# The first units of an attention and feed-forward kernel: new orders on four engines, tokens loaded ahead of the low-rank rows, the rows' split on GpSimd

## What was changed

- SyncE loads all four token tiles of the first pair, then the first v, then the low-rank rows; before, the rows stood behind the first two tiles.
- `split_rows` goes from VectorE, ahead of the second half's statistics, to GpSimd, after the second half's `ln1` and ahead of `cols_low_first`. Its subtractions cover the same 16 rows each.
- TensorE makes weight units 0, 1 and 2 one transposition later, behind `turn_e(FIRST, 3)` and the transposes of the first, second and third residual. ScalarE's high parts of units 0 to 3 move back with them.
- ScalarE normalizes u = 0 before `exp_scaled(1, SECOND, 0)` and `cols_split(1)`; VectorE before `denominator(1, SECOND, 0)` and `cols_lo(1)`. ScalarE converts units 6 and 7, and copies unit 4, before the loop.
- In the loop ScalarE converts unit n + 2 before it copies unit n. GpSimd scales units 6 and 7 ahead of the loop.
- For u = 1, `wkv` and `residual` of channels 2 and 3 go from GpSimd to VectorE (`own_residual`).
- The second normalization of u = 1: `turn_x1` at the end of step 7 (before: in step 8), `ln2` in step 7 ahead of a scaling (8, behind one), `norm` on ScalarE and VectorE, a tile each (both on ScalarE), `turn_n` in steps 8 and 9 (9 and 10).
- `normal1` and the first channel of u = 2 are placed earlier on VectorE, `exp_c(2, 0)` one step earlier on ScalarE.

```diff
@@ -413,10 +413,10 @@
...
         load_mix(0, j)
-    sp.dma_start(rows_raw, lora_rows).then_inc(lora_in, 16)
-    load_v(0, FIRST, 0)
     for j in SECOND:
         load_mix(0, j)
+    load_v(0, FIRST, 0)
+    sp.dma_start(rows_raw, lora_rows).then_inc(lora_in, 16)
     load_cols(0)
...
@@ -595,9 +595,22 @@
...
+    def split_rows():
+        pool.wait_ge(lora_in, 16)
+        pool.wait_ge(ln1_done, 2)
+        for w in range(2):
+            nc.gpsimd.tensor_copy(rows[:, w, :], rows_raw[:, w, :]).then_inc(rows_hi, 1)
+        for w, a in ((0, 0), (1, DN)):
+            pool.wait_ge(*((rows_done, 1) if w else (rows_hi, 2)))
+            low = rows[a:a + RANK, w, :]
+            nc.gpsimd.tensor_tensor(low, rows_raw[a:a + RANK, w, :], low.bitcast(F32),
+                                    ALU.subtract).then_inc(rows_done, 1)
     def cols_low_first():
-        pool.wait_ge(ln1_done, 2)
+        pool.wait_ge(rows_done, 2)
         pool.wait_ge(cols_hi, 1)
...
@@ -624,6 +637,7 @@
...
     ln1(1, SECOND)
+    split_rows()
     cols_low_first()
...
@@ -639,24 +653,25 @@
...
     weight_scale(5)
-    pool.wait_ge(wt_done, EARLY)
+    weight_scale(6)
+    weight_scale(7)
...
         n = EARLY + 2 * i + 2
-        if n < 2 * HT:
+        if 0 < i and n < 2 * HT:
             weight_scale(n)
-        if i in (1, 3, 5, 7):
+        if i in (1, 3):
             wkv(1, SECOND, i // 2)
         hidden_lo(0, FIRST, i)
-        if i in (1, 3, 5, 7):
+        if i in (1, 3):
             residual(1, SECOND, i // 2)
-        if n < 2 * HT:
+        if i == 7:
+            ln2(1, SECOND)
+        if 0 < i and n < 2 * HT:
             weight_scale(n + 1)
...
             ln1(2, ALL, True)
-        if i == 8:
-            ln2(1, SECOND)
         if i == 14:
...
@@ -854,29 +869,32 @@
...
     seed(0, FIRST, 1)
-    weight_hi(0)
     kv_scaled(0, FIRST, 2)
...
     seed(0, FIRST, 2)
-    weight_hi(1)
+    weight_hi(0)
     kv_scaled(0, FIRST, 3)
...
     seed(0, FIRST, 3)
-    weight_hi(2)
+    weight_hi(1)
     weight_centre(4)
...
     exp_k(3)
+    weight_hi(2)
     weight_hi(3)
     weight_centre(5)
-    exp_scaled(1, SECOND, 0)
-    cols_split(1)
     norm(0, FIRST, acc, FIRST[:1])
...
         norm_hi(0, FIRST, k, n_bank[k])
+    exp_scaled(1, SECOND, 0)
+    cols_split(1)
+    weight_centre(6)
+    weight_centre(7)
     kv_scaled(1, SECOND, 0)
     exp_scaled(1, SECOND, 1)
+    weight_hi(4)
     seed(1, SECOND, 0)
...
@@ -884,39 +902,40 @@
...
         hidden(0, FIRST, i)
-        if i == 3:
-            kv_scaled(1, SECOND, 2)
-            seed(1, SECOND, 2)
+        if i == 8:
+            norm(1, SECOND, turn, SECOND[:1])
+        if i == 10:
+            exp_c(2, 0, True)
+            exp_scaled(2, ALL, 0)
+        if 0 < i and n + 2 < 2 * HT:
+            weight_centre(n + 2)
+        if 0 < i and n < 2 * HT:
+            weight_hi(n)
         if i == 6:
...
             seed(1, SECOND, 3)
-        if i == 11:
-            exp_c(2, 0, True)
-            exp_scaled(2, ALL, 0)
-        if n < 2 * HT:
-            weight_hi(n)
-        if n + 2 < 2 * HT:
-            weight_centre(n + 2)
+        if 0 < i and n + 2 < 2 * HT:
+            weight_centre(n + 3)
         if n < 2 * HT:
             weight_hi(n + 1)
-        if n + 2 < 2 * HT:
-            weight_centre(n + 3)
         if i in (0, 4):
...
             kv_scaled(1, SECOND, 1)
+            seed(1, SECOND, 1)
+        if i == 2:
             exp_scaled(1, SECOND, 2)
-            seed(1, SECOND, 1)
         if i == 3:
+            kv_scaled(1, SECOND, 2)
+            seed(1, SECOND, 2)
             exp_scaled(1, SECOND, 3)
-        if i == 8:
-            norm(1, SECOND, turn, SECOND)
-        if i in (9, 10):
-            for k in (2 * (i - 9), 2 * (i - 9) + 1):
+        if i in (8, 9):
+            for k in (2 * (i - 8), 2 * (i - 8) + 1):
                 norm_hi(1, SECOND, k, turn[k % 2])
-        if i == 12:
+        if i == 11:
             exp_c(2, 1, True)
             kv_scaled(2, ALL, 0)
+        if i == 12:
             seed(2, ALL, 0)
...
@@ -988,19 +1007,6 @@
...
 def _(dve):
-    def split_rows():
-        dve.wait_ge(lora_in, 16)
-        for w in range(2):
-            nc.vector.tensor_copy(rows[:, w, :], rows_raw[:, w, :]).then_inc(rows_hi, 1)
-        for w, a in ((0, 0), (1, DN)):
-            dve.wait_ge(rows_hi, w + 1)
-            low = rows[a:a + RANK, w, :]
-            nc.vector.tensor_tensor(low, rows_raw[a:a + RANK, w, :], low.bitcast(F32),
-                                    ALU.subtract).then_inc(rows_done, 1)
     def cols_lo(q):
...
@@ -1106,7 +1112,7 @@
...
-    def last_residual(u, js, c):
+    def own_residual(u, js, c):
...
@@ -1307,7 +1313,6 @@
     stats1(0, FIRST, [mix[:, j, :] for j in FIRST], FIRST)
-    split_rows()
     stats1(1, SECOND, [mix[:, j, :] for j in SECOND], SECOND)
...
@@ -1324,23 +1329,22 @@
...
     numerator(0, FIRST, KT - 1)
-    last_residual(0, FIRST, KT - 1)
+    own_residual(0, FIRST, KT - 1)
     weight_lo(0)
...
     weight_lo(1)
-    denominator(1, SECOND, 0)
     norm(0, 1, acc)
-    cols_lo(1)
     for k in range(KT):
...
     weight_lo(3)
-    prepare_up(0)
+    denominator(1, SECOND, 0)
+    cols_lo(1)
+    prepare(0)
     sums(1, SECOND, 0)
-    prepare_dn(0)
     refine(1, SECOND, 0)
...
@@ -1361,6 +1365,7 @@
...
     numerator(1, SECOND, 2, True)
+    own_residual(1, SECOND, 2)
     prepare_up(5)
...
@@ -1370,33 +1375,36 @@
...
     numerator(1, SECOND, 3, True)
+    own_residual(1, SECOND, 3)
     prepare_up(7)
+    norm_stats(1, SECOND, turn)
+    prepare_dn(7)
     cols_lo(3)
-    prepare_dn(7)
-    prepare_up(8)
-    norm_stats(1, SECOND, turn)
-    prepare_dn(8)
-    prepare(9)
-    prepare_up(10)
+    norm(1, 3, turn)
+    prepare(8)
     norm_lo(1, SECOND, 0, turn[0])
...
     normal1(0, bc_of(1))
-    prepare_dn(10)
+    prepare_up(9)
     norm_lo(1, SECOND, 2, turn[0])
     norm_lo(1, SECOND, 3, turn[1])
+    normal1(1, bc_of(1))
+    prepare_dn(9)
+    prepare_up(10)
+    normal1(2, bc_of(1))
+    prepare_dn(10)
+    product(2, ALL, 0)
+    past_sums(2, ALL, 0)
     prepare_up(11)
-    normal1(1, bc_of(1))
+    full_sums(2, ALL, 0)
     prepare_dn(11)
-    denominator(2, ALL, 0)
+    normal1(3, bc_of(1))
+    sums(2, ALL, 0)
     prepare_up(12)
-    normal1(2, bc_of(1))
+    refine(2, ALL, 0)
     prepare_dn(12)
-    sums(2, ALL, 0)
-    prepare_up(13)
-    normal1(3, bc_of(1))
-    prepare_dn(13)
-    refine(2, ALL, 0)
     numerator(2, ALL, 0, True)
+    prepare(13)
     for c in range(1, KT):
...
@@ -1546,15 +1554,15 @@
...
     turn_e(FIRST, 2)
-    pe.wait_ge(rows_done, 2)
-    weights(0)
     pe.wait_ge(ref_done, 4)
...
     turn_x1_first(0)
+    pe.wait_ge(rows_done, 2)
+    weights(0)
+    turn_x1_first(1)
     weights(1)
-    turn_x1_first(1)
+    turn_x1_first(2)
     weights(2)
-    turn_x1_first(2)
     turn_x1_first(3)
...
@@ -1574,25 +1582,24 @@
...
             weights(n)
-        if i in (1, 3):
-            pe.wait_ge(ref_done, 2 * (KT + i // 2 + 1))
-            turn_e(SECOND, i // 2 + 2)
+        if i in (2, 3):
+            pe.wait_ge(ref_done, 2 * (KT + i - 1))
+            turn_e(SECOND, i)
         if i >= 2:
...
         if i == 8:
-            pe.wait_ge(res_done, 2 * KT)
-            pe.wait_ge(den_done, 2 * KT)
-            turn_x1(2)
-            turn_x1(3)
-        if i == 9:
             turn_n(1, SECOND, 0, turn[0])
             turn_n(1, SECOND, 1, turn[1])
-        if i == 10:
+        if i == 9:
             for k in (2, 3):
...
             weights(n + 1)
+        if i == 7:
+            pe.wait_ge(res_done, 2 * KT)
+            turn_x1(2)
+            turn_x1(3)
...
         up(1, SECOND, i)
```

## The computation

```
k = layernorm(x);  w = -exp(time_decay);  u = time_first
y[t] = (sum_(s<t) e^(w(t-1-s)) e^k[s] v[s] + e^(u+k[t]) v[t]) / (the same sum without v)
x = x + y
n = layernorm(x)
h = relu(n @ w_up + b_up + n @ a_up @ b_up')
x = x + h @ w_down + b_down + h @ a_down @ b_down'
```

## Where the time went without the edit

| what | value |
|---|---|
| median of 3 runs | 804.91 us (804.38 to 805.47) |
| profiled execution | 803.25 us, span 801.5 us |
| granted TensorE clock, mean | 0.999 |
| TensorE matmuls, busy | 763.3 us (95%) |
| TensorE weight loads, busy | 633.3 us (79%) |
| VectorE busy | 541.0 us (68%) |
| ScalarE busy | 333.9 us (42%) |
| GpSimd busy | 320.7 us (40%) |
| HBM read, written | 45.89 MB, 8.42 MB (68 GB/s over the span) |

### One profiled run, no edit

One profiled execution on the slowest core, in us unless ns is written; L12 is line 12 of the kernel. 1 busy time (PEld: TensorE's weight loads), 2 busy tenths in 40 slices (PEclk: granted clock), 3 DMA queues, 4 the chain that ended last, 5 costly groups with the idle time before them and its releaser, 6 DMA issues.

```text
span 801.5 us, 10866 instructions
## 1 busy us (share of the span) xinstructions
PE 763.3 (95%) x3708; PEld 633.3 (79%) x3708; DVE 541.0 (68%) x735; ACT 333.9 (42%) x592; POOL 320.7 (40%) x293
## 2 busy tenths in 40 slices
PE   2689888999999999999999999999999999999998
PEld 2579788988888888888888888888888888888886
DVE  6787599689945988479955898469955898430001
ACT  5676664543343442443343442443243532432121
POOL 6378545336421643236421643236431643212221
PEclk9999999999999999999999999999999999999999
DMA  7374421153002230053002230052002300010001
GB/s 231 94 225 135 146 67 40 28 181 108 1 1 85 99 105 0 0 183 104 1 0 83 100 105 0 0 183 96 9 0 63 138 9 0 0 53 0 1 2 52
DMA packets 34462, 54.68 MB, mean 68 GB/s; under 512 B 7968, under 2 KB 10016, under 8 KB 34432
## 3 DMA queue, kind: packets, MB, share of 16 engines
q1 hardware_dynamic: 34288, 54.32, 21.7%
q10 hardware_dynamic: 144, 0.00, 0.0%
HBM read 45.89 MB, written 8.42 MB: 68 GB/s over the span
## 4 chain that ended last, share of the span: by engine, by line
PE 84%; DVE 7%; issue 3%; ACT 2%; DMA 2%; POOL 1%; SPq 1%; DVEq 0%; POOLq 0%; ACTq 0%
PE y L1509 14%; PE y L1508 14%; PE acc L1526 14%; PE acc L1525 14%; PE y L1506 13%; PE acc L1524 13%; DVE past L1052 2%; DMA wq_dn<-in_q_dn 1%; DMA x_odd<-in_lora_rows 1%; PE acc L1448 1%; ACT dn_hi L714 1%; DVE den L1135 0%; DVE den L1128 0%; DVE den L1087 0%; DVE kv L1066 0%
## 5 line engine op out<-in xcount | busy, mean ns | idle before, releaser
L595 POOL TENSOR_TENSOR h_lo<-relu,h_hi 128x512 fp32r<-128x512 f32 (+1 forms) x137 | 176.4, 1288 | 369.5 <-ACT relu L828 351.3
L822 ACT ACTIVATE h_hi<-y,bias_up 128x512 fp32r<-128x512 f32 (+1 forms) x144 | 92.1, 640 | 320.4 <-PE y L1509 319.9
L1506 PE MATMUL y<-n_hi,up_hi 128*128 128x512 f32 (+1 forms) x576 | 212.9, 370 | 3.2 <-ACT relu L828 3.2
L1509 PE MATMUL y<-n_hi,up_lo 128*128 128x512 f32 (+1 forms) x576 | 214.8, 373 | 0.0
L1526 PE MATMUL acc<-h_lo,dn_hi 128*128 128x512 f32 (+1 forms) x576 | 213.3, 370 | 0.0
L1508 PE MATMUL y<-n_lo,up_hi 128*128 128x512 f32 (+1 forms) x576 | 213.1, 370 | 0.0
L1525 PE MATMUL acc<-h_hi,dn_lo 128*128 128x512 f32 (+1 forms) x576 | 212.7, 369 | 0.0
L1524 PE MATMUL acc<-h_hi,dn_hi 128*128 128x512 f32 (+1 forms) x576 | 212.1, 368 | 0.0
L1506 PEld LDWEIGHTS y<-n_hi,up_hi 128*128 128x128 f32 x576 | 108.6, 188 | 24.3 <-ACT relu L828 4.0
L1508 PEld LDWEIGHTS y<-n_lo,up_hi 128*128 128x128 f32 x576 | 108.5, 188 | 21.8
L1525 PEld LDWEIGHTS acc<-h_hi,dn_lo 128*128 128x128 f32 x576 | 108.3, 188 | 21.0
(11 more groups left out here) (153 smaller groups left out, 732.6 us busy)
## 6 DMA issues: line engine op xcount, KB each, us to landing
vin<-in_ctx_t SPq DMA_DIRECT2D x28, 256.0 KB, 4.9
mix<-in_x_t SPq DMA_DIRECT2D x24, 256.0 KB, 3.3
wq_up<-in_q_up SPq DMA_DIRECT2D x16, 256.0 KB, 2.9
wq_dn<-in_q_dn SPq DMA_DIRECT2D x16, 256.0 KB, 2.9
x_odd<-in_x_t SPq DMA_DIRECT2D x16, 256.0 KB, 3.4
out<-x_even SPq DMA_DIRECT2D x16, 256.0 KB, 5.9
out<-x_odd SPq DMA_DIRECT2D x16, 256.0 KB, 4.9
bc<-scratch SPq DMA_DIRECT2D x6, 512.0 KB, 4.5
```

Source lines behind the costliest of these rows:

```text
L595: nc.gpsimd.tensor_tensor(h_lo[s][:, part], relu[:, relu_columns(js, i)], h_hi[s][:, part].bitcast(F32), ALU.subtract).then_inc(hlo_done, 1)
L822: nc.scalar.activation(h_hi[s][:, part], y1[i % 2][:, cols], ACT.Relu, bias=bias_up[:, i:i + 1]).then_inc(hhi_done, 1)
L1506: nc.tensor.matmul(y1[i % 2][:, cols], up_hi[:, k, cut], n_hi[:, k, cols], start=(k == 0), stop=False)
L1509: last = nc.tensor.matmul(y1[i % 2][:, cols], up_lo[:, k, cut], n_hi[:, k, cols], start=False, stop=(k == KT - 1))
```

## Forecast, written ahead of the run

TensorE's idle time up to about 150 us was taken as the bound, with VectorE's chain ending beside it at the mean. Part 1 0, Part 2 -2.1, Part 3 -6.9 gave -9.0 on 804.91: 795.9 us, range 792.9 to 801.5.

## Measured

Run time went down by 0.91%.

| | before | changed |
|---|---|---|
| median (lowest to highest) | 804.91 us (804.33 to 805.62) | 797.53 us (795.92 to 799.63, 5 runs) |
| ratio, 95% interval | | 0.9909 [0.9892, 0.9927] |
| profiled execution, span | 803.25, 801.5 us | 798.42, 796.3 us |
| mean granted TensorE clock | 0.999 | 0.994 |
| VectorE, GpSimd busy | 541.0, 320.7 us | 543.6, 321.0 us |

It is 7.4 us faster, where 9.0 were predicted. The profiled execution of before lies 1.7 us under its median and that of the changed kernel 0.9 above its own, so between the two profiles there are only 5.2 us of span.

The account below looks back on a forecast made before the run.

Parts of the forecast that it names:

- Part 1: Start of the kernel: load order, split on GpSimd and later first weight units; net 0, between -1.0 and +1.0 us.
- Part 2: First normalization, put ahead of other work on ScalarE and VectorE: TensorE's transposes go from 32.75 to 30.65, -2.1 us.
- Part 3: TensorE's stalls from the first transposes to the third unit's mean: 13.0 us fall to 6.1, -6.9 us.
- scaled weights: TensorE's waits in the weight loop for weights that GpSimd scales late: 6.2 us fall to 2.0.
- second normalization: TensorE's waits around the second normalization, now transposed a half-step earlier: 2.1 us fall to 1.8.
- low parts: TensorE's waits for low parts of weights, with VectorE's first third-unit product now in the weight loop: 1.2 us become 1.5.
- relu: TensorE's wait for ScalarE's hidden work behind the third unit's logarithms: 3.2 us fall to 0.5, as VectorE starts channel 1 earlier.
- mean: TensorE's wait for VectorE's sum_lo at the third unit's mean: 0.3 us stays 0.3.
- rival C: Weight loop: ScalarE's conversion ahead of the copy makes TensorE's next unit wait for loads; some 8 us slower, 811; chance 0.09.
- Rival A: VectorE gains 5.5 us by the mean instead of 11, or the split takes 8: total -5.5, 799.4 us; chance 0.22.
- B: Only Part 2 holds; the stalls up to the mean move and keep their sum: 802.8 us; chance 0.08.
- D: The third unit's chain is fixed by loads of its tokens and scale row, not by orders: 804.9 us; chance 0.05.

Follow-up runs that it names:

- e1: The changed kernel with the load order and the split of the low-rank rows put back as before: 797.27 us, ratio 0.9923 to the kernel before.
- e8: The changed kernel run again unaltered, to show how two profiles of one kernel differ: 797.49 us, ratio 0.9912 to the kernel before.
- e2: The changed kernel with the second half's denominator and columns again ahead of the first normalization on VectorE and ScalarE: 799.77 us, ratio 0.9947.
- e3: The kernel before with only the first normalization moved ahead of the second half's denominator and columns: 803.20 us, ratio 0.9989.
- e4: The changed kernel with the third unit's first scans on VectorE moved behind the low part of weight unit 26: 797.78 us, ratio 0.9924.
- e7: The changed kernel with VectorE's own product and residual of channel 2 behind the low parts of units 14 and 15: 797.54 us, ratio 0.9911.
- e12: The changed kernel with the third unit's first product, scans and denominator behind the low parts of units 26 and 27: 799.75 us, ratio 0.9949.
- e11: The changed kernel with Part 1's load order and split, and Part 2, undone together: 799.89 us, ratio 0.9948 to the kernel before.
- e9: The changed kernel with ScalarE copying before converting, unit 26's low part ahead of the scans, and the last normal1 behind a low part: 795.36 us, ratio 0.9883.
- e5: The changed kernel with ScalarE copying unit n before it converts unit n+2, as before the change: 796.55 us, ratio 0.9903.

## Review

### Why the prediction had the mechanism, and 1.6 us too much

**Part 1, forecast 0: right, as far as e1 can tell.** The first product is at 9.86 (9.8 forecast). The split takes 3.85 us, from 9.45 to 13.30, where I took 4.4: a cast 0.59 each, not 0.8, a subtraction 1.30. The first residual ends at 18.58 (19.1 forecast), channel 3 of the first half comes 0.3 us earlier rather than 0.25 later, and e1 finds nothing to undo. The estimate by the Trainium skill ("GPSIMD Engine Reference", section 4.1) was a split of 3.6 and -0.4 for the part. The trace agrees better with that split than with mine; e1 cannot tell -0.4, or even -1, from 0.

**Part 2, forecast -2.1: right at its place, with a condition that I had not seen.** Both halves begin to be normalized at 29.12 and 29.13 and the transposes come at 30.08; in e8 ScalarE begins at 30.25 and they come at 31.16. The forecast, 30.65, lies between. e2 puts the part at 1.9 to 3.1 us. But alone it is worth 0.9 (e3). The step that failed there is "its scaled values reach ScalarE before hidden 0 ... free": ScalarE waits for the displaced denominator, 1.14 us, with unit 6's conversion behind it. I had asked only who needs hidden 0. At 40.3 in the kernel before stands unit 6 (40.27), not up-projection 2, which begins at 42.68, and unit 6 hangs on a conversion that stands behind hidden 0. That the change converts unit 6 ahead of it, which I had not tied to part 2, is what I read out of e3 and e2 together; no run moved those two conversions alone.

**Part 3, forecast -6.9: here is the step that was mis-sized.** Against the profile:

| waits, us | before | forecast | changed |
|---|---|---|---|
| scaled weights | 6.2 | 2.0 | 1.0 |
| second normalization | 2.1 | 1.8 | 1.7 |
| low parts | 1.2 | 1.5 | 6.3 |
| relu | 3.2 | 0.5 | 0 |
| mean | 0.3 | 0.3 | none listed |
| sum | 13.0 | 6.1 | 9.0 |

Four of the five lines came out at the forecast or under it. The fifth, "VectorE's first product of the third unit moves into the weight loop, so I leave 1.5", was 4.8 us too small. I had looked at what VectorE must finish by the mean, and called its total "even", not at what would stand ahead of each low part. The total was not even either: VectorE's busy time rose by 2.6 us (541.0 to 543.6), and the two owned pairs took 1.92 and 1.19 us, not 0.9 each. Three things make up 5.0 of the 6.3: the owned residual (1.45 us), the scans (1.84) and a copy behind a conversion that waits for a load (1.73). The last is rival C's mechanism, at one pair and not at six or seven; the landing there takes 7.10 us, as one did before (7.06 in the earlier trace rows), and in e8 the same wait is 0.38. The other two are in e8 as well (1.45 and 1.85), and its low parts come to 6.1 us. e4, e7 and e12 each moved one such operation and found the wait again within three units: VectorE had hardly any idle time there. Measured alone, part 3 is -4.2 (e11), and -4.0 by the waits.

**VectorE and the mean.** I forecast channel 1 at 102 and sum_lo at 133.3. They came at 106.73 and 139.09, since channel 1 stands behind the last low part, which itself waits 0.41 us for ScalarE's copy of TensorE's last unit. From there both engines run with hardly a pause. The mean follows sum_lo's end by 0.14 us, as it did when the profile listed it as the releaser (0.15), and the last matmul's start by 0.22. So the two still end together, within an estimated 0.1 us (0.22 less the 0.12 of a matmul), and e12's 33.9 is the one case in which it isn't 33.2. Rival A, VectorE gaining 5.5 us at the mean instead of 11, thus describes the pair of profiles (5.2) better than the forecast did; its 799.4 is above the measured median all the same. B is excluded by e11, D by the result.

**What the sum left out: TensorE's pace.** The windows of the changed kernel:

```profile
30.00:32.00 2.00, 1.92 (x9) 1.83 (x10) 0.80 (x2) 1.14 (x3) 1.09 (x2) 0.50 0.52 156
32.00:34.00 2.00, 2.00 (x11) 2.00 (x11) 2.00 (x5) 1.96 (x6) 0.02 (x1) 0.50 0.00 0
...
96.00:98.00 2.00, 1.95 (x13) 1.98 (x14) 2.00 (x3) 1.05 (x2) 1.66 (x2) 0.73 0.21 76
98.00:100.00 2.00, 2.00 (x12) 2.00 (x11) 1.97 (x3) 0.07 (x1) 1.05 (x1) 0.50 0.00 0
```

TensorE stood for 2.74 us before the first pair and for 1.84 just before the second; the granted clock is then at its lower level (0.50, 1.2 GHz), and a matmul of 256 columns takes 0.21 us from start to start instead of 0.12. 21 are slow, four in the kernel before, and two units take 1.17 and 1.24 us instead of the 0.67 of the earlier trace rows: 17 x 0.093 + 1.1 = 2.7 us. So for the two profiles: start -2.7, waits -4.0, pace +2.7, together -4.0 of the measured -5.2; the other 1.2 I could not place (pauses under 0.15 us are not listed).

The pace is not a cause of its own size beside the waits, since the one takes the place of the other. In e8 TensorE runs at full pace behind unit 28 and waits instead, and it is slow behind unit 16 and then hardly waits for the residual:

```profile
72.88 1.09 PE L1483 MATMUL turn<-ident,x_even 128*128 128x128 f32 x8 [0.20 <-DVE x_even L1127]
...
101.56 0.63 PE L1456 MATMUL acc<-ident,wq_dn 128*128 128x128 f32 x4 [1.30 <-DVE up_lo L1024]
```

From unit 28 to the mean the changed kernel's profile takes 43.87 us and e8 43.17; from unit 16 to the residual's transposes e8, slow there, takes 9.33 and the changed kernel 9.05. So each slow stretch costs 0.7 and 0.3 us net, less than the 1.5 us by which its own matmuls and unit are longer: what releases TensorE next is VectorE's queue, and a slower TensorE only waits less for it.

**How near the forecast was, and what of that is luck.** On the medians the miss is 1.6 us, between the two profiles it is 3.8 (9.0 against 5.2), because the profiled execution of before lies under its median and that of the changed kernel above. Part 3 alone is 2.7 us short (4.2 instead of 6.9), and parts 1 and 2, which together bring 2.9 to 3.1 us beside it instead of 2.1 (e11 against e8 and the changed kernel, by the ratios), make up for some of it. The mechanism, named waits taken away ahead of the mean, is shown; that the number lies so near is in part luck.

### What to carry to other kernels

When an engine beside the bound one is full, taking a wait away by moving work onto it or across it moves the wait to the next operation that releases the bound engine: list, for each such operation, what now stands ahead of it, and take work out rather than elsewhere. One move at a time gained nothing here (e4, e7, e12); several together, with ScalarE's old order, gave e9 some 2.3 us. Don't put an operation that waits for a load ahead of one that the bound engine waits for, unless something shows that the first is late without it (here the old order, e5, was no slower). An early gain counts only when what follows it on the other engines is brought forward as well, which an experiment with that part alone shows at once.

### What the hardware showed beyond that

**The clock after short waits.** In the kernel before no 2 us window from 29 to 37 us and none from 96 to 100 is under 1.00, with a wait of 4.0 us ahead of the former. In the changed kernel both places are at 0.50. In e8, the same kernel, the second place ran at full pace after a wait of 1.85 us, and another did not, after a wait of 1.45:

```profile
66.00:68.00 2.00, 2.00 (x11) 2.00 (x11) 1.72 (x4) 1.29 (x3) 0.00 (x0) 0.50 0.75 277
...
98.00:100.00 2.00, 2.00 (x20) 2.00 (x18) 1.98 (x2) 1.12 (x2) 1.03 (x1) 1.00 0.00 0
```

So the place of it changes from one execution to the next, and no run here shows what decides it. Half pace is also found where the record says 1.00: in e9 from 32.15 to 34.07 (the window above, 11 matmuls in 2 us), and for four matmuls of the kernel before at 34.8 and of e8 at 33.2. The distance between the starts of matmuls of one size tells the pace; the granted clock alone doesn't.

**VectorE beside GpSimd.** The product at 61.34 takes 1.09 us and the addition after it 0.83, where the same addition at 72.62 takes 0.42. They end 0.28 and 0.27 us after GpSimd's scaling (60.85 + 1.30) and hidden low part (62.12 + 0.91) do. The copy of 128x2 at 94.37 takes 0.94 us, 0.14 in the median of its kind, and ends at 95.31, GpSimd's scaling at 95.29. Three more of these copies are long, at 108.50, 171.42 and 178.88 us (0.64, 1.20 and 1.19 us), and each ends 0.02 to 0.04 us after a GpSimd operation. The Trainium skill, "SBUF — State Buffer", section "SBUF: two separate sides", says that the two engines share a pair of ports which one of them holds for its whole instruction; these ends agree. Two of the three low parts that TensorE waited longest for stood behind such operations.

**GpSimd's small operations.** A subtraction on 16 partitions of 512 took 1.30 us, on 32 partitions 1.27: twice the partitions took no longer.
